# Splitting the bias rows of a mixture of experts on GpSimd instead of on ScalarE and VectorE

### What is the reference?

```python
def _L0_ffn_ref(x, scale, gate_w, gate_b, mlp1_w, mlp1_b, mlp2_w, mlp2_b):
    t = x * jax.lax.rsqrt(jnp.mean(x * x, axis=-1, keepdims=True) + EPS) * scale
    g = jnp.einsum('bth,eh->bte', t, gate_w) + gate_b
    vals, idx = jax.lax.top_k(g, K)                       # K = 4 of E = 16
    w = jax.nn.softmax(vals, axis=-1)
    route = jnp.sum(jax.nn.one_hot(idx, E, dtype=t.dtype) * w[..., None], axis=-2)
    route_e = jnp.moveaxis(route, -1, 0)
    def step(acc, p):
        w1, b1, w2, b2, r = p
        h = jnp.einsum('bth,ih->bti', t, w1) + b1
        s = _swiglu(h)
        y = jnp.einsum('bti,hi->bth', s, w2) + b2
        return (acc + r[..., None] * y, None)
    acc, _ = jax.lax.scan(step, jnp.zeros_like(x), (mlp1_w, mlp1_b, mlp2_w, mlp2_b, route_e))
    return x + acc
```

### What does the change do?

All 14 splits of blocks 1 to 7 go to GpSimd's `rows_split`, which did only block 0 before; they are placed between GpSimd's late router parts in `after_first`. `rows_high` on ScalarE and `rows_low` on VectorE go away. SyncE issues the load of block b's rows at the head of block b's loads, ahead of its first pair, where it was behind pair 5 of block b-1; the waits for the routes in DRAM move with it.

```diff
@@ SyncE
                 for b in range(NB):
+                    if b == 1:
+                        eng.wait_ge(R["kept"], 16 * NT * (NB - 3))
+                    elif b == 5:
+                        eng.wait_ge(R["kept"], 16 * NT * (NB - 1))
+                    elif b == 7:
+                        eng.wait_ge(R["kept"], 16 * NT * NB)
+                    if b:
+                        load_rows(F, dram, b)
                     for q in range(0 if b else NR, NQ):
...
                         load_pair(F, dram, b, q)
-                        if q == 5 and b + 1 < NB:
-                            rows_kept(R, b + 1)
-                            load_rows(F, dram, b + 1)
@@ GpSimd
-            def rows_split(F):
-                b = 0
+            def rows_split(F, b):
                 wait(eng, rows_in, 48 * (b + done(F) + 1))
                 eng.tensor_copy(rows_r[:, b, :], rows_f[:, :]).then_inc(rows_hi, 1)
...
             def after_first(R, F):
+                rows_split(F, 1)
                 router_stash(R, NB - 2)
+                for b in range(2, 4):
+                    rows_split(F, b)
                 router_chain(R, NB - 1)
+                for b in range(4, 5):
+                    rows_split(F, b)
                 router_stash(R, NB - 1)
+                for b in range(5, NB):
+                    rows_split(F, b)
@@ ScalarE
-            def rows_high(F, b):
-                wait(eng, rows_in, 48 * (b + done(F) + 1))
-                eng.activation(rows_r[:, b, :], rows_f[:, :], ACT.Copy).then_inc(rows_hi, 1)
-
             def late_router(R, F, b, q):
-                if q == 7 and b + 1 < NB:
-                    rows_high(F, b + 1)
@@ VectorE
-            def rows_low(F, b):
-                wait(eng, rows_hi, b + done(F) + 1)
-                eng.tensor_tensor(rows_r[PSTEP:PSTEP + NE, b, :], rows_f[PSTEP:PSTEP + NE, :],
-                                  rows_r[PSTEP:PSTEP + NE, b, :].bitcast(F32), ALU.subtract).then_inc(rows_lo, 1)
-
             def late_router(R, F, b, q):
-                if q == 0 and b:
-                    rows_low(F, b)
```

More of the change, by code:

```diff
@@ L334, in free @@
                         eng.wait_ge(M["g"], NT * NB)
[L336 to L342, removed]
             def routes(R, F, dram, finish=None):
@@ L480, in step @@
                 if not first:
-                    rows_split(F1)
+                    rows_split(F1, 0)
                 if first:
@@ L550, in step @@
                     eng.wait_ge(F1["out"], NQ * NB)
-                    rows_split(F2)
+                    rows_split(F2, 0)
                 if first:
```

### What does the profiler show before the change?

How to read it: one execution, slowest core, us unless ns; L and a number is a source line. 1 busy time by engine, 2 the same in 40 slices (tenths; PEclk the granted TensorE clock), 3 DMA queues, 4 the chain that set the end, 5 groups by cost and what they waited for, 6 DMA issues and landing times. The chain is left out here.

```text
span 753.9 us, 13635 instructions
## 1 busy us (share of the span) xinstructions
PE 716.9 (95%) x3800; PEld 580.1 (77%) x3800; DVE 627.6 (83%) x1498; ACT 578.0 (77%) x1096; POOL 242.9 (32%) x389
## 2 busy tenths in 40 slices
PE   4999999999999999978999999799989999999997
PEld 3678778788788878757888888688778887887885
DVE  3478887899899899847789898589869998998986
ACT  2667676988988988756787777577769889889885
POOL 2336455000024010015667667477660000420000
PEclk9999999999999999999999999899999999999999
DMA  9000011654455555200000000000136555555651
GB/s 264 4 2 3 4 36 58 220 185 173 170 201 172 174 186 186 83 0 1 2 1 2 4 3 1 9 0 2 31 112 219 176 193 178 212 183 176 223 197 46
DMA packets 29232, 77.13 MB, mean 102 GB/s; under 512 B 4883, under 2 KB 9454, under 8 KB 29166
## 3 DMA queue, kind: packets, MB, share of 16 engines
q1 hardware_dynamic: 29012, 76.36, 30.3%
q10 hardware_dynamic: 154, 0.00, 0.0%
HBM read 73.73 MB, written 2.62 MB: 101 GB/s over the span
## 5 line engine op out<-in xcount | busy, mean ns | idle before, releaser
L692 ACT ACTIVATE s_ring<-ps,b1T 128x512 f32<-128x512 f32 x256 | 172.5, 689 | 36.4 <-PE ps L1599 35.2
L1118 DVE SCALAR_TENSOR_TENSOR s_ring<-s_ring,top_col,r_all 128x1024 f32<-128x1024 f32 x128 | 166.3, 1300 | 21.2 <-ACT s_ring L692 20.2
L1125 DVE TENSOR_TENSOR s_lo<-s_ring,s_hi 128x1024 fp32r<-128x1024 f32 x128 | 156.2, 1220 | 3.0 <-ACT s_hi L698 3.0
L698 ACT ACTIVATE s_hi<-s_ring 128x1024 fp32r<-128x1024 f32 x128 | 135.2, 1056 | 9.5 <-DVE s_ring L1118 8.9
L1573 PE MATMUL ps<-s_hi,w_hi 128*128 128x512 f32 x256 | 102.0, 399 | 2.8 <-DVE s_lo L1125 2.8
L1597 PE MATMUL ps<-ffn_hi,w_hi 128*128 128x512 f32 x256 | 104.0, 406 | 0.0
L1575 PE MATMUL ps<-s_hi,w_lo 128*128 128x512 f32 x256 | 101.3, 396 | 0.0
L1574 PE MATMUL ps<-s_lo,w_hi 128*128 128x512 f32 x256 | 101.3, 396 | 0.0
L1599 PE MATMUL ps<-ffn_hi,w_lo 128*128 128x512 f32 x256 | 101.1, 395 | 0.0
L1598 PE MATMUL ps<-ffn_lo,w_hi 128*128 128x512 f32 x256 | 101.1, 395 | 0.0
L1573 PEld LDWEIGHTS ps<-s_hi,w_hi 128*128 128x128 f32 x256 | 48.1, 188 | 17.5 <-DVE s_lo L1125 6.1
(11 more groups left out here) (232 smaller groups left out, 1556.8 us busy)
## 6 DMA issues: line engine op xcount, KB each, us to landing
r_all<-route_dram SPq DMA_DIRECT2D x128, 512.0 KB, 4.1
out_dram<-X SPq DMA_DIRECT2D x8, 256.0 KB, 4.4
X<-in_L_attn_a_x_dram SPq DMA_DIRECT2D x1, 1536.0 KB, 10.5
rows_f<-route_dram SPq DMA_DIRECT2D x48, 32.0 KB, 2.9
w_rows<-in_L_ffn_mlp_w_dram SPq DMA_DIRECT2D x1, 1024.0 KB, 6.9
route_dram<-route_cols SPq DMA_DIRECT2D x64, 8.0 KB, 1.5
X<-in_L_attn_a_x_dram SPq DMA_DIRECT2D x2, 256.0 KB, 3.3
in_rows<-in_L_attn_b_W_in_dram SPq DMA_DIRECT2D x1, 384.0 KB
```

Of the source, the lines that this page charges most:

```text
L692: eng.activation(s_ring[q % NR][:, e % 2, :], bank(e % 4), ACT.Silu, bias=b1T[:, e:e + 1], scale=ALPHA).then_inc(F["act"], 1)
L698: eng.activation(s_hi[q % NR][:, :, :], s_ring[q % NR][:, :, :], ACT.Copy).then_inc(F["hi"], 1)
L1118: eng.scalar_tensor_tensor(out=s_ring[q % NR][:, :, :], in0=s_ring[q % NR][:, :, :], scalar=top_col[:, 0:1], in1=r_all[q % NR][:, :, :], o ...
L1125: eng.tensor_tensor(s_lo[q % NR][:, :, :], s_ring[q % NR][:, :, :], s_hi[q % NR][:, :, :].bitcast(F32), ALU.subtract).then_inc(F["lo"], 1)
```

### How long did it take before?

| what | value |
|---|---|
| time, median of 3 runs | 755.62 us (752.8 to 755.74) |
| profiled execution, time and span | 755.62 us, 753.9 us |
| busy over the span: TensorE, VectorE, ScalarE, GpSimd | 95%, 83%, 77%, 32% |
| busy from 206 to 230 us (first mixture stage): TensorE, VectorE, ScalarE, GpSimd | 24.00, 23.68, 20.79, 7.93 us |
| busy from 183 to 206 us: the same | 23.00, 20.42, 21.23, 0.00 us |
| granted TensorE clock | 0.993 of full speed over the span, 1.00 in these stretches |
| loads of the rows, issue to landing | 2.9 us (median of 48) |

### What was expected?

The prediction took TensorE to set the pace in the feed-forward stages, with VectorE close behind. Of at most about 4 us saved it counted 1 to 2, from 755.6 to 754.2 us, with 80% between 750.5 and 757.0 us.

### What happened to the run time?

New time over old: 1.0129, so slower.

| | before | after |
|---|---|---|
| time, median | 755.01 us (4 runs, 752.8 to 755.74) | 764.60 us (4 runs, 763.29 to 765.02) |
| ratio, 95% interval | | 1.0129 (1.0103 to 1.0154) |
| span of the profiled execution | 753.9 us | 762.4 us |
| busy: TensorE, VectorE, ScalarE, GpSimd | 95%, 83%, 77%, 32% | 95%, 83%, 75%, 37% |
| mean granted TensorE clock | 0.993 | 0.984 |

The change does what it says: ScalarE and VectorE have 14 instructions fewer each, GpSimd 28 more.

The account below looks back on a forecast made before the run.

Parts of the forecast that it names:

- The step that failed: At the block sums, the new row load comes about 20 us early, against a 2.9 us load and 1.9 us split.
- 26 us: On GpSimd, the 14 moved splits take 0.61 plus 1.26 us each, 26 us in all.
- Idle for 40 us and more at a stretch: In the feed-forward stages, GpSimd is idle this long and can take the moved copies and subtractions.
- TensorE set the pace: In the feed-forward stages, TensorE is busy for all 24.00 us between 206 and 230 us; VectorE shows 23.68 us.
- The path to a slower kernel that was named: Every new GpSimd operation stalls VectorE 1.05 us; router-block excess reaches TensorE, giving 761 us; over 0.5% slower: chance 0.08.
- milder case: Half of the 28 new GpSimd operations overlap VectorE badly: it loses 14.7 us where it is freed of 9.5.
- a gain of 1 to 2 us: Over the whole kernel, at most about 4 us come off, of which 1 to 2 us are counted.
- TensorE would hardly notice: If half the new operations slow VectorE, costing it 14.7 us against 9.5 freed, TensorE is hardly affected.

### Why was the prediction wrong?

**The main cause.** The change slowed the kernel by 9.6 us because one split in each mixture stage, that of block 4, stands behind a nine-operation router chain in GpSimd's queue. The chain ended at 230.64 us, the split at 232.52 us, and TensorE had wanted the rows at about 229.9 us: it waited 2.7 us, and 2.8 us in the other stage. With nothing but block 4's split put ahead of the chain the kernel took 756.18 us instead of 764.60 us; with nothing but that split moved, in the kernel before, it took 763.31 us instead of 755.11 us.

**The step that failed.** The prediction said that the new load comes about 20 us before the sum needs the rows, that a split takes 1.9 us, and that even a split three times as long would be in time. This measured the split's duration and forgot its place. The rows of block 4 were loaded from 209.8 us on and the split itself took 1.9 us, but it could not begin until 230.58 us. The trace before had the numbers: GpSimd's chain ran there from 221.75 to 233.51 us and block 4's sum began at 231.02 us.

```profile
221.75 2.28 POOL L423 TENSOR_TENSOR rt_small<-rt_mv,eps 128x4 f32<-128x4 f32 x1 [50.35 <-DVE rt_mv L1020]
...
231.02 0.39 PE L1570 MATMUL ps<-rows_r,b_st 80*128 80x512 f32 x1
...
233.31 0.20 POOL L438 TENSOR_TENSOR rt_small<-rt_small,rt_mv 128x4 f32<-128x4 f32 x1
```

The length of the splits was off too, but not by enough to matter: the 14 took 44.6 us on GpSimd, 3.2 us each, where the prediction had 26 us and allowed for three times as long. "Idle for 40 us and more at a stretch" was true of GpSimd and told nothing of the one moment that counted.

**What was not in the sum at all.** Behind each of the two pauses the granted clock went to half (1.2 GHz) for 3.4 us, and the step to the next block took 1.64 us more than before. So of the 9.4 us that the block starts account for, 5.8 are the two late sums and 3.3 the two steps behind them.

**What held.** TensorE set the pace, and nothing was gained where nothing went wrong: ScalarE and VectorE lost 28 instructions, and the three steps from block 0 to block 3 took 70.31 us in the first stage with and without the change.

**The path to a slower kernel that was named.** The prediction gave 761 us for it, near the measured time, but for another reason: all 28 new GpSimd operations holding up VectorE. In the changed kernel VectorE's weighting and low-part groups grew by 7.6 us and its two router groups by 4.6 us; all of its remaining work grew by 12.7 us, so that it was busy for 3.2 us more although it was freed of 9.5 us. The prediction's milder case, in which VectorE loses 14.7 us and is no better off, was near this. Yet TensorE's waits for the low part rose by only 1.0 us. With block 4's split put ahead of the chain VectorE was busy for 3.4 us more than before, TensorE waited 5.4 us for the low part instead of 2.8 us, the two stages took 3.4 us longer, and the kernel stayed 0.29% slower (0.11 to 0.47%), against a gain of 1 to 2 us that the prediction counted. That this excess comes from the held-up VectorE is what the rows suggest; no run took the contention away alone. "TensorE would hardly notice" was about right for the 14 splits. It was not for more of them: with block 4's split ahead of the chain and the other 12 done twice the kernel took 768.69 us, for the repeated ones load GpSimd and free VectorE of nothing.

The Trainium skill, page "SBUF — State Buffer", section "Who interferes with whom", states that a VectorE instruction with two inputs in SBUF contends with a GpSimd instruction that reads SBUF. The trace agrees: VectorE's weighting and low-part groups both have two tensor inputs in SBUF, and beside a GpSimd subtraction the low part took 2.31 us instead of 1.22 us while GpSimd's took 2.15 instead of 1.26 us.

**Not tried.** The move of the row loads was never run alone. With the loads in the old place and block 4's split moved the ratio was 1.0128, with the loads in the new place and all splits moved 1.0129, and with the loads in the new place and block 4's split ahead of the chain 1.0029, so nothing points to it.

### What carries over to other kernels?

Before work goes to an engine that looks idle, find what stands ahead of it in that engine's own queue at the moment its result is needed, and when that work's inputs arrive; the engine's busy share does not tell. Put the operation that feeds the busiest engine ahead of long chains whose results have time. A pause of the matrix engine should be priced with what follows it: here a wait of 2.8 us cost up to 4.5 us.

### What did the runs show of the hardware?

- The same pause did not always bring the clock down. Of four waits of 2.7 to 2.8 us for block 4's rows, three (both of the changed kernel, one of the kernel with that split alone moved) were followed by a granted clock of 0.50; one, from 230.9 to 233.7 us in that last kernel, was followed by 1.00, and saved its next step 1.5 us.
- Small GpSimd operations took several times as long beside VectorE's large ones. Additions and products on 128x4 elements took 0.20 us where VectorE had only short operations or none. In the chain at 220 us four of them took 1.06 to 1.24 us, while VectorE's operations beside them kept to 1.22 to 1.29 us: here GpSimd alone lost time. The chain of nine took 4.2 us where it ran before the first mixture stage (124.60 to 128.80 us) and 10.1 us inside it. At 4.2 us it would have ended near 224.8 us and block 4's split near 226.7 us, 3 us before TensorE wanted the rows (an estimate from these times).
- The price of moved work is not in proportion to the GpSimd operations. With block 4's split ahead of the chain, 14 splits made VectorE busy for 3.4 us more and the two stages 3.4 us longer than before; doing 12 of them twice added 16.0 us and 10.7 us to that. The first 14 also took 9.5 us of work off VectorE, and the 12 more took none. That a part of the difference is slack of VectorE that the first ones used up was not shown.
